# The experts' w3 in two pieces, part of the second attention's start moved into cross attention, and waits moved to the sync engine

**Profiler page.** The page is one execution under the profiler, slowest core; times in us unless marked ns, Lnnn a source line. Parts: engine busy times, 40 slices in busy tenths (PEclk is TensorE's granted clock), DMA queues, the critical chain, the costliest instruction groups (busy, mean ns, idle before and its releaser), DMA issues. The chain is left out here.

```text
span 1599.8 us, 30521 instructions
## 1 busy us (share of the span) xinstructions
PE 1445.2 (90%) x9786; PEld 1006.4 (63%) x9787; DVE 926.4 (58%) x2169; ACT 795.4 (50%) x1625; POOL 666.7 (42%) x708
## 2 busy tenths in 40 slices
PE   3799999999959999869999999999845999999997
PEld 2455555556538888745555655565424888888886
DVE  3677677776726777648777787777441323333332
ACT  1266566655635555415665566566512444444442
POOL 4245454454212333354547657664431323323332
PEclk9699999999989999969999999999867999999999
DMA  7533333233123435433334434443493333333331
GB/s 131 154 94 97 101 101 93 84 101 98 50 64 102 160 127 167 150 115 110 101 98 131 128 112 124 128 137 106 160 385 71 51 48 50 48 49 53 50 51 22
DMA packets 175109, 168.09 MB, mean 105 GB/s; under 512 B 48528, under 2 KB 159504, under 8 KB 173968
## 3 DMA queue, kind: packets, MB, share of 16 engines
q1 hardware_dynamic: 150896, 130.86, 27.6%
q0 software_dynamic: 13296, 17.09, 6.3%
q10 hardware_dynamic: 10800, 18.63, 3.5%
HBM read 101.53 MB, written 65.87 MB: 105 GB/s over the span
## 5 line engine op out<-in xcount | busy, mean ns | idle before, releaser
L984 DVE TENSOR_REDUCE self_maxes<-self_row 128x1 f32<-128x384 f32 (+3 forms) x352 | 214.2, 637 | 98.0 <-PE self_row L500 96.4
L984 DVE TENSOR_REDUCE ffn_maxes<-ffn_row 128x1 f32<-128x384 f32 (+3 forms) x352 | 216.0, 636 | 88.5 <-PE ffn_row L500 87.2
L672 ACT ACTIVATE ffn_probs<-ffn_key 128x512 f32<-128x512 f32 (+1 forms) x352 | 186.2, 558 | 96.8 <-PE ffn_key L512 93.4
L672 ACT ACTIVATE self_probs<-self_key 128x512 f32<-128x512 f32 (+1 forms) x352 | 185.6, 558 | 96.2 <-PE self_key L512 92.5
L1664 POOL DMA_INDIRECT out_dram<-y_sb,expert_meta x71 | 114.7, 1616 | 278.2 <-DVE y_sb L1756 184.7
L1101 POOL TENSOR_SCALAR_AFFINE_SELECT self_probs<-self_probs 128x512 f32<-128x512 f32 x128 | 80.5, 635 | 162.5 <-ACT self_probs L672 162.4
L497 PE MATMUL self_row<-k_rows,self_q_rows 96*128 96x384 bf16 (+3 forms) x512 | 133.2, 314 | 15.4 <-DMA k_rows<-self_parts 12.3
L497 PE MATMUL ffn_row<-k_rows,ffn_q_rows 96*128 96x384 bf16 (+3 forms) x512 | 131.1, 308 | 17.1 <-DVE ffn_maxes L984 10.0
L1723 ACT ACTIVATE y_sb<-expert_ht 128x512 f32<-128x512 f32 x71 | 42.4, 597 | 202.8 <-PE expert_ht L1686 202.8
L1712 PE MATMUL expert_out<-x_sb,y_sb 128*128 x568 | 134.5, 379 | 0.8 <-ACT y_sb L1723 0.8
L512 PE MATMUL ffn_key<-ffn_q_rows,k_rows 98*128 98x256 bf16 (+3 forms) x512 | 129.1, 306 | 6.2 <-DMA ffn_q_rows<-ffn_max 4.7
(11 more groups left out here) (319 smaller groups left out, 3395.8 us busy)
## 6 DMA issues: line engine op xcount, KB each, us to landing
split_weights<-y_sb SPq DMA_DIRECT2D x64, 256.0 KB, 2.6
hidden_w<-split_weights ACTq DMA_DIRECT2D x8, 2048.0 KB, 14.4
self_q_rows<-self_parts SPq DMA_DIRECT2D x192, 64.0 KB, 2.3
k_rows<-self_parts SPq DMA_DIRECT2D x192, 64.0 KB, 2.3
ffn_q_rows<-ffn_parts SPq DMA_DIRECT2D x192, 64.0 KB, 2.3
k_rows<-ffn_parts SPq DMA_DIRECT2D x192, 64.0 KB, 2.3
y_sb<-sorted_rows SPq DMA_DIRECT2D x71, 128.0 KB, 2.1
y_sb<-in_L_ffn_w_dram SPq DMA_DIRECT2D x32, 256.0 KB, 3.4
```

The source lines that it names most:

```text
L672: act.activation(probs[g % 2][:, at:at + len(heads) * n], key_ps[(u + g) % 2][:, 0:len(heads) * n], ACT.Exp, scale=DK ** -0.5).then_inc(ex ...
L984: dve.tensor_reduce(maxes[g % 2][:, heads[0]:heads[-1] + 1, qt], row_ps[step % ROW_BANKS][:, 0:len(heads) * n].rearrange("p (h n) -> p h n ...
```

**Old kernel.**

| what | value |
|---|---|
| median of the timed runs | 1601.02 us |
| the profiled execution's own time | 1601.58 us |
| its span | 1599.8 us |
| granted TensorE clock, mean | 0.955 of full speed |
| TensorE busy | 1445.2 us (90%) |
| VectorE / ScalarE / GpSimd busy | 926.4 / 795.4 / 666.7 us |
| cross attention's last product ends, the second attention's first DMA issue | 676.5 us, 677.37 us |
| first row load of the expert stage | 1213.21 us |
| last scatter issued | 1593.26 us |

**Task.**

```python
x = x + attn(layernorm(x))                      # L0_attn_*
x = x + xattn(layernorm(x), ctx_1024)           # L0_xattn_*
# L0_ffn_*
h = layernorm(x, ln1_scale, ln1_shift)
x = x + attention(h, wq, wk, wv, wo, bo)
h = layernorm(x, ln2_scale, ln2_shift)
# moe_ff: top 2 of 8 experts, weight = softmax over the two scores
h1 = silu(einsum('td,edh->eth', h, w1)) * einsum('td,edh->eth', h, w2)   # 256 -> 512
out_e = einsum('eth,ehd->etd', h1, w3)                                   # 512 -> 256
x = x + einsum('etd,te->td', out_e, weight)
```

**Patch.** There are four parts.

- The expert stage's output product: w3 and the turned hidden rows are each used as a high and a low fp32r piece, with three products in place of one float32 product. ScalarE makes the high piece of the hidden rows and VectorE the low one, both from PSUM. Both pieces of w3 are held in SBUF over x_sb and y_sb, so the tile buffers move: one buffer of rows in place of two (tile j+1 is loaded when tile j is turned), one buffer for silu and hidden rows, one for the turned hidden pieces, and the scaled rows stay in PSUM.
- w3 joins w1 and w2 in the stream of cross attention: 48 chunks in place of 32, two and one in turn for each slot. During the second attention the high piece is loaded where w3 was, and the low piece in a job of its own.
- The second attention's wq, wk, wv, gate and norm vectors are loaded during cross attention; VectorE and GpSimd also make the first norm of sequence 0 there. The products of the norm's shift with the weights (24 small ones at the head of TensorE's program) now stand among the first jobs, 16 and then 8.
- The waits for the last scatters, in the routing and at the end of the experts, are on the sync engine's program and not on GpSimd's.

```diff
@@ expert_phase, TensorE
                     if out is not None:
                         e = expert(out)
                         pe.wait_ge(ht_done, out + 1)
+                        if isinstance(out, int) and out == 0:
+                            pe.wait_ge(route["low_in"], E_N * 16)
                         for hc in range(HC):
-                            mm = pe.matmul(out_ps[k][:, 0:D], hidden_t[k][:, hc, :], w3[:, e, hc, :], start=(hc == 0), stop=(hc == HC - 1))
+                            for x, y in SPLIT:
+                                mm = pe.matmul(out_ps[k][:, 0:D], hidden_t[x][:, hc, :], w3[y][:, e, hc, :], start=(hc == 0 and x == y),
+                                               stop=(hc == HC - 1 and x == 1))
                         mm.then_inc(out_full, 1)
@@ expert_phase, sync, ScalarE, VectorE
-                    if not isinstance(j, int) or j + 2 <= MT - 1:
+                    if not isinstance(j, int) or j + 1 <= MT - 1:
                         sp.wait_ge(turned, j + 1)
-                        load(j + 2, k)
+                        load(j + 1, 1 - k)
                     load_meta(j, k, m)
...
                 each_tile(sp, 0, tile)
+                sp.wait_ge(stored[0], (MT // 2 + 1) * 16)
+                sp.wait_ge(stored[1], MT // 2 * 16)
...
                 each_tile(pool, 0, scatter)
-                pool.wait_ge(stored[0], (MT // 2 + 1) * 16)
-                pool.wait_ge(stored[1], MT // 2 * 16)
...
-                        act.activation(hidden_t[k].rearrange("p c n -> p (c n)"), ht_ps[0][:], ACT.Copy).then_inc(ht_done, 1)
+                        act.activation(hidden_t[0][:].rearrange("p c n -> p (c n)"), ht_ps[0][:], ACT.Copy).then_inc(ht_high, 1)
...
+                    if out is not None:
+                        dve.wait_ge(ht_high, out + 1)
+                        dve.tensor_tensor(hidden_t[1][:].rearrange("p c n -> p (c n)"), ht_ps[0][:],
+                                          hidden_t[0][:].rearrange("p c n -> p (c n)"), ALU.subtract).then_inc(ht_done, 1)
...
-                        dve.tensor_tensor(hidden[h], b_ps[h][:], silu[h], ALU.mult).then_inc(hidden_done, 1)
+                        dve.tensor_tensor(hidden[:], b_ps[h][:], hidden[:], ALU.mult).then_inc(hidden_done, 1)
@@ cross_phase
-        CHUNKS = 2 * E_N * KC
-        assert CHUNKS == NSEQ * TT
+        PER_EXPERT = 2 * KC + 2
+        CHUNKS = PER_EXPERT * E_N
+
+        def chunks_upto(slot):
+            return slot + (slot + 1) // 2
+
+        def chunks_of(slot):
+            return range(chunks_upto(slot), chunks_upto(slot + 1))
...
+                def load_ahead():
+                    sp.wait_ge(w_full, 3)
+                    for src, dst in zip((w_next["wq"], w_next["wk"], w_next["wv"]), w_rows):
+                        sp.dma_start(dst, src.rearrange("(c p) n -> p c n", p=P)).then_inc(route["ahead_in"], 16)
+                    for n in ("ln1_scale", "ln1_shift", "ln2_scale", "ln2_shift"):
+                        sp.dma_start(route[n][:], w_next[n].rearrange("(c p) -> p c", p=P),
+                                     allow_slow_non_contiguous=True).then_inc(route["ahead_in"], 16)
+                    sp.dma_start(route["gate"][:], w_next["gate_w"].rearrange("(c p) n -> p c n", p=P)).then_inc(route["ahead_in"], 16)
...
                 for c in range(-1, NSEQ):
                     for qt in range(TT):
-                        n = c * TT + qt
-                        if n >= 0:
+                        if (c, qt) == (3, 1):
+                            load_ahead()
+                        for n in chunks_of(c * TT + qt) if c >= 0 else ():
                             store_halves(n)
                             if n + 2 < CHUNKS:
                                 load_whole(n + 2)
...
+                        if (c, qt) == (4, 3):
+                            next_stats()
+                        if (c, qt) == (5, 3):
+                            next_norm()
...
+                            if (c, qt) == (4, 3):
+                                next_powers()
+                            if (c, qt) == (NSEQ - 1, 2):
+                                next_rows()
...
+                def next_rows():
+                    pool.wait_ge(ahead_powers, 5)
+                    pool.wait_ge(ahead_steps, 4)
+                    pool.wait_ge(scores_done, (NSEQ - 1) * TT)
+                    pool.tensor_tensor(next_hn[:], y_sb[:, 0:TT, 0:D], rstd2[:].unsqueeze(2).to_broadcast([P, TT, D]), ALU.mult)
@@ attention_phase
+                def fold_shift(which):
+                    pe.wait_ge(ahead_in, AHEAD_IN)
+                    for n in which:
+                        for k in range(KC):
+                            for kc in range(KC):
+                                mm = pe.matmul(ctx_ps[:, n * KC + k:n * KC + k + 1], w_loaded[n][:, kc, k * P:(k + 1) * P],
+                                               ln_shift[:, kc:kc + 1], start=(kc == 0), stop=(kc == KC - 1), skip_group_check=True)
+                    mm.then_inc(fold_steps, 1)
...
+                        if kind == PRO and g == 2 and not first:
+                            fold_shift((0, 1))
+                        if kind == PRO and g == 3 and not first:
+                            pe.wait_ge(fold_steps, QK_BIAS)
+                            fold_shift((2,))
...
-                if not first:
-                    pe.wait_ge(weights_in, W_ALL)
-                    pe.wait_ge(consts_in, C_ALL)
-                    for n in range(3):
-                        for k in range(KC):
-                            for kc in range(KC):
-                                mm = pe.matmul(ctx_ps[:, n * KC + k:n * KC + k + 1], w_loaded[n][:, kc, k * P:(k + 1) * P],
-                                               ln_shift[:, kc:kc + 1], start=(kc == 0), stop=(kc == KC - 1), skip_group_check=True)
-                    mm.then_inc(fold_steps, 1)
...
+                def load_low(e):
+                    for i in range(2):
+                        wait_apart(sp, scattered[i], (e + 2 - i) // 2 * 2 * TT * 16, passed["sp"])
+                    sp.dma_start(route["out_w"][1][:, e].bitcast(F32).rearrange("p c n -> p (c n)"),
+                                 out_split_dram[e, :, 1]).then_inc(low_in, 16)
...
                     sp.wait_ge(pads_out, (1 + E_N) * 16)
+                    load_low(NSEQ - 1)
...
                 each_body(pool, body, last)
-                if not first:
-                    for i in range(2):
-                        pool.wait_ge(scattered[i], NSEQ * TT * 16)
```

More of the change, by code:

```diff
@@ L290, in attention_phase @@
         sums = sb("sums", [P, TT, HG])
-        w_loaded = [probs[0][:, n * KC * D:(n + 1) * KC * D].rearrange("p (c n) -> p c n", c=KC) for n in range(3)]
+        if first:
+            w_loaded = [probs[0][:, n * KC * D:(n + 1) * KC * D].rearrange("p (c n) -> p c n", c=KC) for n in range(3)]
+        else:
+            w_loaded, ahead_in = route["w_loaded"], route["ahead_in"]
         ctx_t = hn[:].rearrange("p t d -> p (t d)").rearrange("p (c n) -> p c n", c=KC)
@@ L376, in hooks @@
             for job, off, bank in table.get((g, step), []):
+                if not first and c + off == 0 and job in AHEAD:
+                    continue
                 if 0 <= c + off < NSEQ and (job != "stats0" or c == -1):
@@ L553, in body @@
                     for g, row, key, pvg in slots(c, kind):
+                        if kind == PRO and g == 2 and not first:
[3 more added lines that the diff above has]
+                            fold_shift((2,))
                         if kind == PRO and g == 3:
                             pe.wait_ge(fold_steps, BIAS_DONE)
+                            if not first:
+                                pe.wait_ge(consts_in, C_ALL)
                             product(ctx_ps[:, 0:D], lambda kc: bv_wide[:, kc, :], lambda kc: wo[:, kc, :], fold_steps)
@@ L649, in _ @@
                     load_head_weights(act, 1)
+                    act.wait_ge(weights_in, W_ALL)
                 else:
-                    for n in range(3):
-                        act.dma_start(w_loaded[n], w[("wq", "wk", "wv")[n]].rearrange("(c p) n -> p c n", p=P)).then_inc(weights_in, 16)
-                act.wait_ge(weights_in, W_ALL)
-                if not first:
-                    act.wait_ge(consts_in, C_ALL)
+                    act.wait_ge(ahead_in, AHEAD_IN)
                 for n in range(3):
@@ L745, in load_experts @@
                         act.wait_ge(pv_done, NSEQ * NG)
-                        for e in (3, 4, 7):
+                        for e in (4, 5, 7):
                             load_expert(e)
@@ L957, in body @@
                         if kind == PRO and g == 1:
-                            dve.wait_ge(consts_in, C_ALL)
+                            if first:
+                                dve.wait_ge(consts_in, C_ALL)
+                            else:
+                                dve.wait_ge(ahead_in, AHEAD_IN)
```

(66 more changed lines are left out.)

150 lines of the change are left out of this document (89 added, 61 removed).

**Effect.** Run time went up by 1.4%.

The change made the kernel slower: 1622.99 us (median of four runs, 1620.75 to 1625.68) against 1601.07 us before, a ratio of 1.0139 with a 95% interval of 1.0123 to 1.0155. The forecast was 1578 us.

A forecast was written before the change was run, and what follows sets the result against it. The prediction took TensorE to bound the expert stage, with the scatters close behind. From 1601 us it took 20 (experts) and 8 (second attention), added 6 (cross attention), took 1 (scatter waits): 1578 us, range 1567 to 1589 us.

The forecast's parts named there:

- Cross attention pays 6 us: Cross attention: 48 streamed chunks in place of 32 cost about 4 us of stall, the norm 2 us more.
- The 4 us for the last slots: Cross attention's last slots: two buffers pass one chunk in 3.3 us where 1.5 are wanted in 3.4 us; about 4 us stall.
- The strongest way to be slower: Cross attention: ScalarE blocked 2.5 us in each of 16 double slots holds up softmax, 40 us, 1612 us; slower 0.04.
- The output product takes 1.42 us in place of 1.73 us: Expert stage: twelve fp32r products of 256 columns take about 1.42 us; the float32 product took 1.73 us.
- The forecast's own pace: Expert output product: fp32r products follow each other at 0.125 us at most, read from cross attention.
- The expert stage gains 20 us at 4.92 us a tile: Expert stage: 4.92 us a tile in place of 5.20 us saves 0.28 us x 71 = 20 us.
- TensorE's sum in the forecast: Expert stage: TensorE wants about 4.89 us a tile after the change.
- the scatters close behind TensorE: Expert stage: scatters wait for each other, 1.56 us issue plus 3.13 us idle, 4.69 us, slower where the loop turns.
- The single buffers of rows and hidden rows do not bind: Expert stage: single buffers should not hold up the loop, since a row load lands in 2.1 us.
- The second attention gains 8 us: Start of second attention: weights and norm no longer waited for; some 5.5 us before its first projection; saves about 8 us.
- The early norm costs 2 us in cross attention: Cross attention: making the second attention's first norm there adds 2 us.
- The moved waits for the scatters give back 1 us: Routing and end of experts: the moved waits for the last scatters save 1 us.

**Why the prediction was wrong.**

The direction was wrong, by one term. **The main cause of the measured outcome:** w3's 16 more chunks made ScalarE wait for chunks in cross attention, and the softmax behind it, so that this stage took 256.8 us in place of 212.5 us, 44 us more, against some 22 us that the other two stages gave back. The chunks came late because GpSimd, which frees the load buffers by making the low pieces, had an addition that waits for VectorE in front of them. With the stream cut back to 32 chunks alone, the stage took 220.6 us and the kernel 1583.0 us in place of 1623.0 us. It was waiting, not work: with all 48 chunks kept and one addition moved behind the low pieces in GpSimd's program, the stage took 228.1 us and the kernel 1591.8 us, faster than before the change.

- *Cross attention pays 6 us* (4 us of stall in the last slots, 2 us for the norm). This is the step that failed: it put the stall of every slot but the last ones at nothing, and gave no reason. The round of a buffer, 6.5 us from load to stores, was read in the last sequence, where GpSimd has nothing else to do, and the stall was looked for there alone. But in every other sequence GpSimd first waits for VectorE's norm and adds the value bias, and only then makes the low pieces of the first slot. Before, ScalarE wanted one chunk a slot and had both buffers full while GpSimd stood; with two chunks in the first slot both were used up, and the third came 5.9 us late. One period of a sequence went from 23.7 us to 28 us, and to 30 us where the early norm is. The 4 us for the last slots were about right: from the fourth last softmax to the last pass 13.3 us after the change and 10.2 us before, 3.1 us more.
- *The strongest way to be slower* named this: ScalarE blocked behind a late chunk, holding up the softmax, 40 us, 1612 us in all. The mechanism was right, and its size nearly (the stage lost 44 us, some 7 of them by the early norm); the chance given to it, 0.04, was not. That the size fits is in part luck: it was put down to each double slot with 2.5 us, by no row, and the trace has one long wait in each sequence, 5 to 6 us in most, and others of 0.2 to 5.5 us besides.
- *The output product takes 1.42 us in place of 1.73 us.* It did, to the hundredth. The forecast's own pace of at most 0.125 us a product bounds it only at 1.50 us.
- *The expert stage gains 20 us at 4.92 us a tile.* It gained 10.3 us, at 5.05 us a tile. TensorE's sum in the forecast was 4.89 us, and every other tile comes to about that (4.85 us); the others take 5.23 us, with a gap of 0.4 us at the first hidden product that the profile puts down to nothing. The forecast also had the scatters close behind TensorE, at 4.69 us; they are not: nearly all start 0.9 to 1.2 us after the end of their own result, before as after, VectorE never waited for one from 1300 to 1500 us, and the last two of the kernel before stand 3.52 us apart. So the term was mis-sized by half, and the cause of the gap stays open.
- *The single buffers of rows and hidden rows do not bind.* They didn't: from 1300 to 1500 us no engine waits for a row load.
- *The second attention gains 8 us.* It gained 11.5 us in the changed kernel, 10.5 us of them ahead of its first projection, which comes 5.05 us after the stage begins in place of 15.59 us; the forecast had 5.5 us. The stage took 521.3 to 526.9 us in the kernels that start it in this way, so the 11.5 us are good to a few us only.
- *The early norm costs 2 us in cross attention.* It costs 7.2 us, mis-sized by more than three times. With 32 chunks and the norm 181.4 us pass from the stage's first softmax to its last, with the norm left out 174.2 us, and in the kernel before 174.4 us. VectorE works 4.3 us on it, in two pieces that stand ahead of a softmax's maximum, and each piece costs a second time two slots later; why the second time was not looked for.
- *The moved waits for the scatters give back 1 us.* No run separates this term.

With the costs as they are, 44 us more in cross attention stand against 11.5 and 10.3 us less in the two stages behind it, and 2 us less in self attention, which the change leaves as it was.

The Trainium skill says, in "DMA: Bandwidth & Descriptors", section "Rules for kernel authors", that a DMA is to be issued early and waited for late, so that its fixed cost overlaps. The kernel before agrees: its chunk loads took 3.4 us each, and the copies waited 1.3 us for them from 480 to 660 us. The kernel after shows what stands before the issue: a load for which ScalarE stood 5.86 us landed 3.7 us after its issue, against a median of 3.3 us, so it was late because its buffer was free late, not because it was long. The Trainium skill's "FP8 and Floating Point Precision", section "TensorE Precision Notes", counts true FP32 as four passes; the trace has 1.73 us for four such products and 1.42 us for twelve of fp32r, 0.43 against 0.12 us each, 3.7 times, which is close to four.

**What to carry to other kernels.**

A stream that rides along in the slots of another computation has no price of its own as long as a chunk is always there; when its rate is raised, follow one buffer through every engine that must let it go, in each slot of the steady state, and ask what stands ahead of that step in the engine's program. The last sequence is no sample of the others: here it was the only one without the addition. An engine with a low busy share (GpSimd had 58 us of 160) can still be the one that holds the stream, if its program has a wait for something else in front. And an engine that feeds the critical path (ScalarE with the softmax, which stood 4.8 us behind one late copy with its input ready) should not wait for a transfer between two of its critical instructions: first mend the order of the engine that frees the buffer. A further buffer at one end alone moves the wait to the other end: a third load buffer gave back 12 us here, the order 31 us. Lastly, work moved ahead into another stage costs what that stage's critical engine loses: 4.3 us of norm on VectorE cost 7.2 us.

**What the runs showed of the hardware.**

A DMA landed in about the same time although the traffic in cross attention rose: from 139 to 169 GB/s between 480 and 640 us, with a chunk's load at 3.4 us before and 3.3 us after (medians of the whole trace), and at 198 GB/s in the kernel with GpSimd's order mended still 3.3 us.

The clock was lower as well where TensorE waited: from 480 to 640 us the granted clock was 0.99 before and 0.94 after. It is plainest at the stage's end, behind the last late copies: from 716 to 719 us TensorE worked at 1.2 GHz (granted 0.50), and its products of 256 columns started 0.21 us apart; before the change they started 0.12 us apart, at 2.4 GHz (granted 1.00, 674 to 677 us). From the last softmax to the stage's end passed 10.1 us in place of 7.7 us. How much of the stage's loss is the clock's was not separated: the kernel with the third load buffer was as idle from 480 to 640 us (137.7 us busy of 160) and had 0.96.

TensorE's gap of 0.4 us in every second tile of the expert loop is there in all kernels with the product in pieces that were looked at, always at the same instruction; before the change it was 0.2 us, once in four tiles.
